# Two-layer transformer tower on one core: an attention layer's stages in one program per engine, and the experts' shares added in the next layer's projections

**Trace summary.** The page is one execution under the profiler, slowest core; times in us unless marked ns, Lnnn a source line. Parts: engine busy times, 40 slices in busy tenths (PEclk is TensorE's granted clock), DMA queues, the critical chain, the costliest instruction groups (busy, mean ns, idle before and its releaser), DMA issues. The chain is left out here.

```text
span 4506.7 us, 89140 instructions
## 1 busy us (share of the span) xinstructions
PE 4060.3 (90%) x34580; PEld 1907.0 (42%) x34580; DVE 3269.1 (73%) x3951; ACT 2668.8 (59%) x5088; POOL 421.7 (9%) x785
## 2 busy tenths in 40 slices
PE   7589999999999966999999175999999999997798
PEld 5223333333333255888888141333333333333565
DVE  6699999999999545222222367999999999992998
ACT  3258888888888811333333021888888888884111
POOL 3000000000000001111111400000000000000000
PEclk9779999999999975999999686999999999998999
DMA  3311111111111022444444232111111111101000
GB/s 105 112 31 37 34 42 40 35 37 42 38 33 41 13 82 77 169 170 172 175 168 152 69 101 70 31 43 43 39 36 44 41 38 40 44 22 50 9 14 15
DMA packets 171768, 287.99 MB, mean 64 GB/s; under 512 B 74451, under 2 KB 127526, under 8 KB 166438
## 3 DMA queue, kind: packets, MB, share of 16 engines
q1 hardware_dynamic: 156950, 156.47, 11.6%
q0 software_dynamic: 14480, 126.79, 7.9%
HBM read 229.13 MB, written 53.22 MB: 63 GB/s over the span
## 5 line engine op out<-in xcount | busy, mean ns | idle before, releaser
L452 DVE TENSOR_REDUCE Bc_tile_max<-Bc_ps_max 128x1 f32<-128x1024 f32 x1024 | 1204.5, 1220 | 127.4 <-PE Bc_ps_max L366 100.8
L452 DVE TENSOR_REDUCE Ac_tile_max<-Ac_ps_max 128x1 f32<-128x1024 f32 x1024 | 1204.4, 1220 | 126.1 <-PE Ac_ps_max L366 99.7
L430 ACT ACTIVATE Bc_probs<-Bc_ps_s 128x512 f32<-128x512 f32 x2048 | 1110.5, 596 | 269.8 <-PE Bc_ps_s L383 247.7
L430 ACT ACTIVATE Ac_probs<-Ac_ps_s 128x512 f32<-128x512 f32 x2048 | 1110.5, 596 | 269.8 <-PE Ac_ps_s L383 247.7
L383 PE MATMUL Ac_ps_s<-Ac_q_rows,Ac_k_rows 99*32 99x512 bf16 x8192 | 628.6, 382 | 9.0 <-ACT Ac_probs L430 9.0
L383 PE MATMUL Bc_ps_s<-Bc_q_rows,Bc_k_rows 105*32 105x512 bf16 x8192 | 628.1, 382 | 9.1 <-ACT Bc_probs L430 9.1
L1545 DVE SCALAR_TENSOR_TENSOR Me_prod<-Me_ps_h,Me_wts,Me_gated 128x256 f32<-128x256 f32 (+1 forms) x273 | 132.4, 485 | 572.7 <-ACT Me_gated L1516 554.0
L394 PE MATMUL Ac_ps_o<-Ac_probs,Ac_v_ones 128*32 128x512 f32 x4096 | 533.0, 595 | 10.2 <-ACT Ac_out_t L436 7.4
L394 PE MATMUL Bc_ps_o<-Bc_probs,Bc_v_ones 128*32 128x512 f32 x4096 | 532.7, 595 | 10.2 <-ACT Bc_out_t L436 7.4
L1484 PE MATMUL Me_ps_h<-Me_rows_t,Me_wts 128*128 128x256 f32 (+1 forms) x2028 | 446.4, 380 | 7.0 <-DMA Me_wts<-in_experts,Me_which 7.0
L364 PE MATMUL Ac_ps_max<-Ac_k_rows,Ac_q_rows 48*128 48x512 bf16 x1024 | 406.0, 441 | 49.7 <-DMA Ac_low_half<-A_parts_k 27.8
(11 more groups left out here) (290 smaller groups left out, 3305.4 us busy)
## 6 DMA issues: line engine op xcount, KB each, us to landing
M_slot_out<-Me_outs SPq DMA_DIRECT2D x39, 256.0 KB
Ac_q_rows<-A_parts_q SPq DMA_DIRECT2D x128, 64.0 KB
Ac_k_rows<-A_parts_k SPq DMA_DIRECT2D x64, 128.0 KB
Ac_spread<-A_inv SPq DMA_DIRECT2D x128, 64.0 KB, 2.0
Bc_q_rows<-B_parts_q SPq DMA_DIRECT2D x128, 64.0 KB
Bc_k_rows<-B_parts_k SPq DMA_DIRECT2D x64, 128.0 KB
Bc_spread<-B_inv SPq DMA_DIRECT2D x128, 64.0 KB, 2.0
A_parts_q<-Ap_partsq SPq DMA_DIRECT2D x24, 256.0 KB, 2.4
```

Of the source, the lines that this page charges most:

```text
L430: nc.scalar.activation(probs[n % PROBS][:], ps_s[bank_turn(h, n) % 3][:], ACT.Exp, scale=scale).then_inc(exp_done, 1)
L452: nc.vector.tensor_reduce(tile_max[:, h.slot % 2, n // QB, n % QB // MW:n % QB // MW + 1], ps_max[p % 2][:].rearrange("p a n -> p (a n)"), ...
```

**Old kernel.**

- median of 3 runs: 4510.43 us (4508.75 to 4514.91)
- profiled execution: 4508.47 us, span 4506.7 us, mean granted clock 0.942
- TensorE busy: 4060.3 us (90%)
- VectorE busy: 3269.1 us (73%)
- ScalarE busy: 2668.8 us (59%)
- GpSimd busy: 421.7 us (9%)
- VectorE, row maxima of one layer (L452): 1204.5 us, 1220 ns each
- ScalarE, exponentials of one layer (L430): 1110.5 us, 596 ns each

**Task.**

```python
h = tok(x, ...)                                   # adaptive embedding, projected to 256
h = h + attn0(layernorm(h), ...)                  # 16 heads of 16; k and v from a latent of 64
h = h + experts(layernorm(h), ...)                # 8 experts of 816, the best 2 of each token, weighted
h = h + attn1(layernorm(h), ...)                  # 16 heads of 16, with a linear bias on the scores
h = h + fp4_ffn(layernorm(h), ...)                # 704 wide, inputs and weights rounded to FP4
# each attention
score = einsum('bhnd,bhmd->bhnm', q, k) * scale + bias
out = einsum('bhnm,bhmd->bhnd', softmax(score), v)
out = out.transpose(0, 2, 1, 3).reshape(B, N, C) @ Wp + bp
```

**Modification.** Projections, core and output projection of an attention layer become one block in `attention_layer`. The projections borrow the buffers of the core: weights and intermediate rows lie in the tiles for probabilities and outputs, the parts in the buffers of heads 2 and 3 (one copy each, where ScalarE now writes the first part), and PSUM is passed round as four single banks. From the sixth chunk on, three pairs of row maxima stand after each of four places in the chunk (36 of 44 pairs; the other 8 after the last chunk). The parts of a head are loaded as soon as the first sequence is stored; what the maxima need has a semaphore of its own. At the end the output weights and the chunks of the first sequence are fetched during the last head, and the bias is added ahead. In the second layer the experts' rows are gathered by chunks of four tiles into one set of buffers, added, measured and turned into means two chunks ahead of the projection, in place of `combine` and `norm_stats`.

```diff
+class Units:
+    def __init__(self, latent):
+        self.names = ["q0", "q1"] + (["lat"] if latent else []) + ["k0", "k1", "v0", "v1"]
+        self.chunks = TILES // CHUNK
+    def n(self, chunk, name):
+        if name[0] == "t":
+            if chunk == 0:
+                return int(name[1])
+            return 2 + (chunk - 1) * (len(self.names) + 2) + (len(self.names) - 4) + int(name[1])
+        at = self.names.index(name)
+        late = at >= len(self.names) - 4 and chunk < self.chunks - 1
+        return 2 + chunk * (len(self.names) + 2) + at + (2 if late else 0)
+    def bank(self, chunk, name):
...
+def attention_layer(nc, resid, stats, ident, w, w_out, b_out, alibi, scale, tag, shares=None):
...
+        sb, pm, sem = alloc(nc, ctx, tag)
+        values = sb("values", [128, PAIRS, SEQ // 128, HEAD_DIM], F32)
+        mean, rstd = sb("mean", [128, TILES], F32), sb("rstd", [128, TILES], F32)
+        if shares is None:
+            norm_stats(nc, stats, mean, rstd, tag + "n")
...
+        split_of = lambda t: t.rearrange("p (k d) -> p k d", k=HALVES)
+        rows = [probs[:, 2 * s:2 * s + 2, :].rearrange("p a (j d) -> p (a j) d", d=DIM) for s in range(2)]
+        rows_t = [probs[:, 4 + 2 * s:6 + 2 * s, :] for s in range(2)]
+        whole = [probs[:, 8 + 2 * x:10 + 2 * x, :] for x in range(2)]
+        left = [probs[:, 12 + 2 * x:14 + 2 * x, :] for x in range(2)]
+        wq = split_of(out_t[0][:])
+        wk = out_t[1][0:KD, 0:KN * DIM].rearrange("p (k d) -> p k d", k=KN)
+        wv = out_n[0][0:KD, 0:KN * DIM].rearrange("p (k d) -> p k d", k=KN)
+        if latent:
+            wl = spread[:, 0:HALVES * LATENT].rearrange("p (k d) -> p k d", k=HALVES)
+            bias_qk = spread[:, 128:128 + 2 * HALVES].rearrange("p (x f) -> p x f", x=2)
+            bias_l = spread[0:LATENT, 132:133]
+            bias_v = spread[:, 256:512]
+            lat = out_n[1][0:LATENT, :]
+        def part(x, k):
+            home = (low_half[3][:, k * 1024:(k + 1) * 1024] if x == 0 else
+                    q_rows[3][:, k * 1024:(k + 1) * 1024] if k < 2 else k_rows[3][:, 0:1024])
+            return home.rearrange("p (f n) -> p f n", f=HALVES)
...
+        if shares:
+            slots, weight, slot_out = shares
+            which = sb("which", [128, CHUNK * 2], I32)
+            got = [(q_rows[2], k_rows[2])[s // 2][:].bitcast(F32)[:, s % 2 * 512:s % 2 * 512 + 512
+                                                                 ].rearrange("p (k d) -> p k d", k=2) for s in range(CHUNK)]
+            a, b, var, root, inv_root = (sb(n, [128, CHUNK], F32) for n in ("a", "b", "var", "root", "inv_root"))
...
+        wo = split_of(low_half[0][:, 0:1024].bitcast(F32))
+        bo = low_half[0][:, 1024:1536].bitcast(F32)
+        EARLY = KT * QB // MW + AHEAD * QB // MW
+        FROM, STEP = CH + 1, 3
+        def early_pairs(n, place):
+            first = ((n - FROM) * 4 + place) * STEP
+            return range(min(EARLY, max(0, first)), min(EARLY, max(0, first + STEP)))
...
+            def fetch_chunk(n):
+                view = attended.rearrange("(b f h) d n -> b (h d) f n", b=BATCH, f=HALVES)
+                sp.dma_start(fetched_t[n], view[n // CH, :, :, n % CH * 512:(n % CH + 1) * 512]).then_inc(fetched[n], 16)
...
+            for n in range(CHUNKS):
+                if n == CH:
+                    for x in range(2):
+                        sp.wait_ge(stored[x], 48 * CH)
+                    load(Head(0, 0))
+                for x in range(2):
+                    store(x, n)
+                if n == CH:
+                    load(Head(0, 1))
+            for x in range(2):
+                sp.wait_ge(stored[x], 48 * CHUNKS)
+            sp.wait_ge(rows_normed, CHUNKS)
+            load(Head(0, 2))
             place_max(Head(0, 0))
...
+                if h.n == heads - 1:
+                    sp.wait_ge(scored, (heads - 2) * NB)
+                    for k in range(HALVES):
+                        sp.dma_start(wo[:, k, :], w_out[k * 128:(k + 1) * 128, :]).then_inc(wo_in, 16)
+                    sp.dma_start(bo, b_out.unsqueeze(0).to_broadcast([128, DIM])).then_inc(wo_in, 16)
+                    for s in range(2):
+                        sp.wait_ge(kept[s], 16 * QB * (heads // 4 + 1))
+                    for n in range(CH):
+                        fetch_chunk(n)
...
+            def gather(n):
+                pool.wait_ge(added_share, n * CHUNK * 2)
+                nc.gpsimd.tensor_copy(which[:], slots[:, n * CHUNK:(n + 1) * CHUNK, :].rearrange("p a k -> p (a k)"))
+                pool.drain()
+                for s in range(CHUNK):
+                    for k in range(2):
+                        nc.gpsimd.indirect_dma_start(got[s][:, k, :], None, slot_out, bass.IndirectOffsetOnAxis(
+                            ap=which[:, s * 2 + k:s * 2 + k + 1], axis=0)).then_inc(gathered, 16)
...
+            def project_out(n):
+                pe.wait_ge(fetched[n], 16)
+                if n < 2:
+                    pe.wait_ge(wo_in, 16 * (HALVES + 1))
+                    pe.wait_ge(max_reduced, heads * NM)
+                else:
+                    pe.wait_ge(added, n - 1)
+                to = ps_max[n % 2][:].rearrange("p a (j d) -> p (a j) d", d=DIM)
+                for j in range(CHUNK):
+                    for k in range(HALVES):
+                        m = nc.tensor.matmul(to[:, j, :], fetched_t[n][:, k, j * 128:(j + 1) * 128], wo[:, k, :],
+                                             start=k == 0, stop=k == HALVES - 1)
+                m.then_inc(projected, 1)
+            turn(0)
+            for n in range(CHUNKS):
+                halves = [rows_t[n % 2][:, k, :] for k in range(HALVES)]
+                turned(n)
+                if n == 0:
+                    pe.wait_ge(wq_in, 16 * HALVES * (2 if latent else 1))
+                project(n, "q", wq, halves)
+                maxima(early_pairs(n, 0))
+                if n == 0:
+                    pe.wait_ge(w_in, 16 * (2 * KN + (2 * HALVES + 2 if latent else 0)))
+                if latent:
+                    to = bank_for(n, "lat")
+                    for k in range(HALVES):
+                        m = nc.tensor.matmul(to[0:LATENT, :], wl[:, k, :], halves[k], start=k == 0, stop=k == HALVES - 1)
+                    m.then_inc(filled, 1)
+                if n < CHUNKS - 1:
+                    turn(n + 1)
+                maxima(early_pairs(n, 1))
+                if latent:
+                    pe.wait_ge(drained[units.bank(n, "lat")], units.round(n, "lat"))
+                project(n, "k", wk, [lat] if latent else halves)
+                maxima(early_pairs(n, 2))
+                for v in range(2):
+                    to = bank_for(n, f"v{v}")
+                    for j in range(2):
+                        at = (2 * v + j) * 128
+                        for k in range(KN):
+                            src = (lat if latent else halves[k])[:, at:at + 128]
+                            m = nc.tensor.matmul(to[:, j * DIM:(j + 1) * DIM], src, wv[:, k, :], start=k == 0, stop=k == KN - 1)
+                    m.then_inc(filled, 1)
+                maxima(early_pairs(n, 3))
+            maxima(late_pairs())
...
+            def add_shares(n):
+                dve.wait_ge(gathered, (n + 1) * CHUNK * 32)
+                for k in range(2):
+                    for s in range(CHUNK):
+                        t = n * CHUNK + s
+                        if k:
+                            dve.wait_ge(added_share, n * CHUNK * 2 + s + 1)
+                        nc.vector.scalar_tensor_tensor(row(t), got[s][:, k, :], weight[:, t:t + 1, k], row(t), ALU.mult, ALU.add
+                                                       ).then_inc(added_share, 1)
+                for s in range(CHUNK):
+                    dve.wait_ge(added_share, n * CHUNK * 2 + CHUNK + s + 1)
+                    m = row_stats(nc, resid, stats, n * CHUNK + s)
+                m.then_inc(chained, 1)
+                done = n * 11 + 1
+                m0, v0, m1, v1 = (stats[:, n * CHUNK:(n + 1) * CHUNK, k] for k in (1, 2, 4, 5))
+                dve.wait_ge(chained, done)
+                nc.vector.tensor_tensor(a[:], m0, m1, ALU.subtract)
+                nc.vector.tensor_tensor(b[:], v0, v1, ALU.add)
+                nc.vector.tensor_tensor(mean[:, n * CHUNK:(n + 1) * CHUNK], m0, m1, ALU.add).then_inc(chained, 1)
...
+            def split_rest(x, n):
+                for f in range(HALVES):
+                    unit = f"{'qk'[x]}{f}"
+                    dve.wait_ge(drained[units.bank(n, unit)], units.round(n, unit))
+                nc.vector.tensor_tensor(left[x], whole[x], part(x, 0), ALU.subtract).then_inc(split[x], 1)
+                dve.wait_ge(split[x], n * 3 + 1)
+                if n:
+                    dve.wait_ge(stored[x], n * 48)
+                nc.vector.tensor_copy(part(x, 1), left[x]).then_inc(split[x], 1)
+                dve.wait_ge(split[x], n * 3 + 2)
```

(151 more changed lines are left out.)

1037 lines of the change are left out of this document (424 added, 613 removed).

**Effect.** Faster: a run takes 2.4% less time than it did.

The kernel after takes 4399.88 us, median of four runs (4398.15 to 4400.33), against 4509.59 us before in the same comparison: the ratio is 0.9755, 95% interval 0.9738 to 0.9772, which is 110 us less. The profiled execution has a span of 4398.5 us.

The account below looks back on a forecast made before the run. TensorE and VectorE were taken to fill the steady core, unchanged, so gains lay between stages: 64 + 25 + 70 = 159 us, less 14 for lockstep, giving 4365 us, range 4325 to 4420.

Parts of the forecast that it names:

- The steady core: Core of both attention layers: TensorE and VectorE work head after head, and this steady part is left as it is.
- End of a layer: From the last inversion through the output projection: 60 us before, about 25 after, so 35 us less, in both layers.
- the term of about 25 us: End of each layer after the change: normalising, storing, fetching and four chunks left, about 25 us.
- Second layer's front: Last expert copy to steady core: gathers at 17.5 us a chunk, steady work near 2730 instead of 2794, 64 us less.
- First layer's front: Projections to core: the 23.6 us load wait and the gap between batches go; row maxima queue behind loads; 25 us less.
- 36 maxima moved: First layer's projections: 36 maxima move among projections that already fill VectorE, so only the load wait and batch gap go.
- 14 us off for lockstep: Interleaved part: 14 us taken off the gain, as engines pass through two pairs of banks and four single ones.
- The strongest way to slower: Stores behind heads' loads and one gather-buffer set: 16 us per chunk, both layers, adds 256, about 4620 us; slower 0.03.

**Why the prediction was right in direction, and where it mis-sized the parts.**

The outcome: 110 us less (4399.9 us), where 145 us less was forecast (4365 us). The main cause is work that now runs across stage edges where engines stood before. With the output projection alone put back as a stage of its own in both layers the kernel took 4436.1 us instead of 4399.9: 36 us. With the gathers of the experts' rows alone put back before the second layer it took 4443.4 us: 43.5 us. With the first heads' loads and all row maxima put behind the projections it took 4410.7 us: 11 us. The early loads alone are 18 of that, and moving the maxima gives 7 back (with only the maxima behind the projections it took 4392.7). If these add up, some 19 us are left, and the traces show most of that in the first layer's front, where nothing is gathered: with loads and maxima late it is still 16.7 us shorter than before (1445.9 against 1462.6). There the gap of 8.9 us between the two sequences' projections is gone (they take 111 us, not 122), and the wait for the core's first loads is 16.4 us without the barrier, where it was 23.6. That the parts add up was not tested.

Point by point:

- *The steady core stays as it is.* Right: its maxima take 1219 ns after, 1220 before, and TensorE is busy for 992 of 1000 us in the middle of each core in both traces.
- *End of a layer: 35 us less, twice.* Right in mechanism, too large by 14 us a layer on average: 19.0 and 22.7 us. The step that failed is the term of about 25 us from the last inversion to the end, for normalising, storing, fetching and four chunks of eight: it was 34.5 in the second layer. At the forecast's own 4.4 us a chunk, its 25 left only some 7 for the way from the inversion to the fifth chunk's addition, and that took 19.8: 13.7 us to the chunk's first matmul, through four small transfers in series, and 6.1 for the chunk, whose matmuls ran 5.97 us instead of 3.62, at a granted clock of 0.61 on average (levels 1.2 and 2.4 GHz) after 6 us without work. The chunks behind it went faster than forecast, 3.45 us each. The inversion also waits for an addition now, 2.3 us. This is the largest miss, 28 us for both layers.
- *Second layer's front: 64 us less, with a chunk of gathers every 17.5 us.* 51.4. The gathers of a chunk took about 20 us, so the last additions came some 10 us later than forecast, and this was a real bound: with two sets of buffers in turn the kernel took 4383.1 us, 16.8 less.
- *First layer's front: 25 us less, as the wait of 23.6 us for the loads goes.* 18.5. The wait of 23.6 us and the gap of 8.9 between the sequences come to 32.5, so the 25 left some 7.5 for the row maxima queueing behind another head's loads, which the forecast named. That size was about right: with only the placing of the first head's maxima moved ahead of those loads the kernel took 4385.3 us, 7 us less in each layer. What the sum put at nothing, though the forecast named it as a danger, is that the early loads also stand ahead of the next stores: ScalarE stood 13.4 us for one. With all maxima behind the projections and the loads late too, this wait was gone and the projections ended 12.5 us earlier, so of the 18 us that early loads gained in both layers only 5 came in the first.
- *36 maxima moved among the first layer's projections give nothing, since VectorE is full there.* Nearly right, by two effects that the forecast did not part. With all maxima behind the projections the kernel took 4392.7 us, 7 less than with them interleaved; but with them interleaved and the placing not queued it took 4385.3. So the interleaving gains some 4 us a layer, and the queued placing took 7.
- *14 us off for lockstep.* This allowance covered part of the misses, by luck of size and not by a reason that was shown: VectorE did wait up to 4.4 us at a time for interleaved maxima, but no run isolates what that cost, and the interleaving as a whole gained. The last feed-forward took 2.4 us longer, for a reason that stays open.
- *The strongest way to slower*, each chunk losing 16 us to queued stores and one set of buffers, had both mechanisms right and the extent wrong: ScalarE stood for 13.4 us in one chunk of the first layer, not in all eight, and the single set of buffers cost some 5 us a chunk in the second (20 us a chunk, 15 with two sets).

**What to carry to other kernels.**

Price a removed stage edge by what the engines did there: the barrier, the loop's break, the first loads' wait, and the tail of small transfers; such merges gave most of the gain here (36 and 43.5 of 110 us), while the careful interleaving of maxima into chunks where VectorE was already full gave some 4 us a layer, and only once three small transfers stood in the right place. When loads are pulled forward, look at what they stand ahead of in the same queue: a store that frees a single buffer, or three small transfers that the next stage waits for. A gather into one set of buffers pays issue, landing and use in series; a second set is worth its SBUF as long as nothing else then paces the chunk.

**What the runs showed of the hardware that was not expected.**

- An indirect transfer's issue on GpSimd took 0.95 us beside VectorE's additions of the experts' rows, and up to 1.66 us beside its casts and subtractions in the projections, so a gather of eight took 11.4 us instead of 9.7 (from 2539.4 and 2484.8 us to the end of the last issue of each: 2550.8 and 2494.5).
- SyncE took 8.5 us to issue a head's 14 loads in the first layer (139.5 to 148.1 us), about 0.6 us each. With three small transfers issued ahead of such a head's loads instead of behind them, 7 us of waiting went in each layer.
- After 6.07 us without a matmul TensorE's granted clock was 0.61 from 4050 to 4057 us, and 16 matmuls took 5.97 instead of 3.62 us.
